# Two more units of the score maxima ahead of a fused attention loop, two fewer in its first steps

### Which function is being tuned?

```python
x = x + 0.5 * ffn(layernorm(x))
x = x + attn(layernorm(x))
x = x + 0.5 * ffn(layernorm(x))

def ffn(x):                       # hidden 384, weights integers times 1/127
    return (silu(x @ w_gate.T) * (x @ w_up.T)) @ w_down.T

def attn(z):                      # z: (1, 2048, 128), 16 heads of 64
    q = z @ wq @ fcq_w + fcq_b
    k = z @ wk @ fck_w + fck_b
    v = z @ wv @ fcv_w + fcv_b
    scores = einsum('bihd,bjhd->bhij', q, k) / sqrt(64)
    out = einsum('bhij,bjhd->bihd', softmax(scores), v)
    return out.reshape(b, n, 1024) @ fco_w + fco_b
```

### What was edited?

The unit lists of TensorE and VectorE ahead of the loop get two more units, numbers 24 and 25 (units 8 and 9 of block 1), behind the scores of step 1 on TensorE. The loop then starts at unit 26, and only steps 2 and 3 have a third unit instead of steps 2 to 5. The number of units done at the start of step 6 stays 36, and the step from which the tail's order applies stays 52.

```diff
--- before.py
+++ after.py
@@ -54,7 +54,7 @@
 SPLIT = (1, 2)
 H_RING = 4
 UNITS = TPB * NTB
-AHEAD = 24
+AHEAD = 26
 WARMING = 28
 WARM_STEP = 7
 WARM_END = 13
@@ -66,7 +66,7 @@
 MAX_BANKS = 3
 UNITS_PER_STEP = 2
 EARLY = 2
-CATCH_UP = 4
+CATCH_UP = 2
 SHIFT_STAGES = 5
 STAGES_PER_UNIT = 2
 HEAD_COLUMNS = EMBED + 2
@@ -97,7 +97,7 @@
     *maxima(0, 4, 5), "T1 2", *maxima(0, 5, 6), "qp 1", *maxima(0, 6, 7), "K 2", "V 1", "T1 3", *maxima(0, 7, 8),
     "qp 4", *maxima(0, 8, 10), "K 3", *maxima(0, 10, 11), "qp 2", "V 3", *maxima(0, 11, 12), "qp 7",
     *maxima(0, 12, 13), "qp 5", *maxima(0, 13, 15), "V 2", *maxima(0, 15, 16), "G 0", *maxima(1, 0, 1), "G 1",
-    *maxima(1, 1, 2), "nm 0", "qp 6", *maxima(1, 2, 4), "scores 0", *maxima(1, 4, 8), "scores 1")
+    *maxima(1, 1, 2), "nm 0", "qp 6", *maxima(1, 2, 4), "scores 0", *maxima(1, 4, 8), "scores 1", *maxima(1, 8, 10))
 SCALAR_BEFORE = each(
     "norm0 0", "cast 0", "T0 0", "cast 1", "H0 0", "cast 2", "T0 1", "cast 3", "H0 1", "H0 2", "norm0 2", "H0 3",
     "H0 4", "norm0 3", "T0 2", "H0 5", "HP0 3", "MH 0", "HP0 4", "HP0 5", "T0 3", "H0 6", "wvS 0", "H0 7", "HP0 6",
@@ -109,7 +109,7 @@
     "tallest 0", "T0 2", "H0 5", "tallest 1", "D0 0", "ln1 0", "H0 6", "H0 7", "T0 3", "ranges 0", "H0 8", "D0 1",
     "ln1 1", "H0 9", "scales 0", "H0 10", "H0 11", "D0 2", "ln1 2", "K 0", "qp 0", "D0 3", *maxima(0, 0, 1), "ln1 3",
     *maxima(0, 1, 3), "K 1", *maxima(0, 3, 5), "norm1 3", "c 0", *maxima(0, 5, 7), "K 2", *maxima(0, 7, 11), "K 3",
-    *maxima(0, 11, 16), "shift 0", *maxima(1, 0, 2), "nm 0", *maxima(1, 2, 8))
+    *maxima(0, 11, 16), "shift 0", *maxima(1, 0, 2), "nm 0", *maxima(1, 2, 10))
 POOL_BEFORE = each(
     "ln0 0", "ln0 1", "bk 0", "ln0 2", "ln0 3", "bv_fo 0", "HP0 3", "HP0 4", "HP0 5", "ln1 0", "HP0 6", "ranges 0",
     "HP0 7", "HP0 8", "ln1 1", "norm1 1", "values 0", "ln1 2", "X1 0", "ln1 3", "X1 1", "X1 2", "qp 1", "X1 3",
```

### What did one profiled run look like?

The page is one execution under the profiler, slowest core; times in us unless marked ns, Lnnn a source line. Parts: engine busy times, 40 slices in busy tenths (PEclk is TensorE's granted clock), DMA queues, the critical chain, the costliest instruction groups (busy, mean ns, idle before and its releaser), DMA issues.

```text
span 205.0 us, 6008 instructions; the slowest of 8 cores (204.1 to 205.0 us)
## 1 busy us (share of the span) xinstructions
PE 195.8 (96%) x2397; PEld 133.8 (65%) x2397; DVE 155.1 (76%) x343; ACT 173.6 (85%) x239; POOL 160.4 (78%) x140
## 2 busy tenths in 40 slices
PE   7999999999989999999999999999999989999793
PEld 7975775755633566666666666666666657777692
DVE  2379985899999966866876786696686678889643
ACT  2359999599879999999989989989999997997611
POOL 7669889958979999999999999999999994000010
PEclk9999999999999999999999999999999999999999
DMA  5991000111100000000000000000000000000000
GB/s 139 250 200 18 3 2 5 26 26 41 45 19 0 5 3 0 3 4 0 5 0 3 0 4 3 0 3 0 3 2 5 3 0 4 3 0 5 3 0 26
DMA packets 11357, 4.41 MB, mean 22 GB/s; under 512 B 6849, under 2 KB 11074, under 8 KB 11330
## 3 DMA queue, kind: packets, MB, share of 16 engines
q1 hardware_dynamic: 10770, 3.51, 8.3%
q10 hardware_dynamic: 560, 0.52, 1.1%
HBM read 3.10 MB, written 0.13 MB: 16 GB/s over the span
## 4 chain that ended last, share of the span: by engine, by line
PE 78%; DVE 15%; issue 3%; ACT 3%; POOL 0%; DVEq 0%; POOLq 0%
PE banks L1252 12%; PE banks L1253 12%; PE banks L1092 12%; PE banks L1319 7%; PE banks L1323 7%; PE banks L1321 6%; PE banks L1331 6%; DVE pm L874 5%; PE banks L1139 4%; PE banks L1085 4%; PE banks L1074 2%; DVE Pl L986 1%; ACT work L762 1%; DVE KK L870 1%; ACT Ph L752 1%
## 5 line engine op out<-in xcount | busy, mean ns | idle before, releaser
L559 POOL TENSOR_TENSOR Pl<-work,Ph 128x1024 f16<-128x1024 f32 x52 | 108.7, 2127 | 0.9 <-ACT work L762 0.9
L874 DVE TENSOR_REDUCE pm<-banks 128x1 f32<-128x512 f32 x128 | 86.6, 689 | 25.9 <-PE banks L1092 25.3
L762 ACT ACTIVATE work<-banks,scales 128x1024 f32<-128x1024 f32 x63 | 69.7, 1112 | 1.3 <-PE banks L1253 1.3
L752 ACT ACTIVATE Ph<-banks,scales 128x1024 f16<-128x1024 f32 x59 | 65.9, 1117 | 5.4 <-PE banks L1253 5.2
L1319 PE MATMUL banks<-TT,Ph 128*128 128x65 f16 x512 | 57.7, 192 | 0.8 <-DVE fo_u L997 0.6
L1323 PE MATMUL banks<-TT,Pl 128*128 128x65 f16 x512 | 57.8, 194 | 0.0
L1321 PE MATMUL banks<-TT,Ph 128*128 128x64 f16 x512 | 57.6, 191 | 0.0
L1321 PEld LDWEIGHTS banks<-TT,Ph 128*128 128x128 f16 x512 | 47.2, 97 | 12.0
L1319 PEld LDWEIGHTS banks<-TT,Ph 128*128 128x128 f16 x512 | 48.1, 98 | 7.7 <-DVE fo_u L997 1.2
L1252 PE MATMUL banks<-QQ,KK 128*128 128x512 f16 x128 | 48.4, 378 | 0.9 <-ACT work L762 0.5
L1253 PE MATMUL banks<-QL,K 66*128 66x512 f16 x128 | 48.6, 380 | 0.0
(11 more groups left out here) (157 smaller groups left out, 254.8 us busy)
## 6 DMA issues: line engine op xcount, KB each, us to landing
X<-in_z SPq DMA_DIRECT2D x3, 256.0 KB, 7.0
fo_u<-in_fco SPq DMA_DIRECT2D x1, 512.0 KB
QQ<-QQ SPq DMA_DIRECT2D x16, 32.0 KB, 1.9
QL<-shift_parts SPq DMA_DIRECT2D x28, 0.5 KB, 2.0
fqT<-in_fcq SPq DMA_DIRECT2D x1, 260.0 KB, 4.7
fkT<-in_fck SPq DMA_DIRECT2D x2, 128.0 KB, 4.5
fvT<-in_fcv SPq DMA_DIRECT2D x2, 128.0 KB, 6.1
K<-KK SPq DMA_DIRECT2D x4, 64.0 KB, 2.0
```

The costliest lines, as they stand in the source:

```text
L559: nc.gpsimd.tensor_tensor(Pl[:, t % RING, :], Pf[:, t % FULL_RING, :], Ph[:, t % RING, :], ALU.subtract).then_inc(lo_ready, 1)
L752: nc.scalar.activation(Ph[:, t % RING, :].rearrange("p (k q) -> p k q", k=KPS), scores, ACT.Exp, scale=scales[:, 2:3])
L762: nc.scalar.activation(Pf[:, t % FULL_RING, :].rearrange("p (k q) -> p k q", k=KPS), scores, ACT.Exp, scale=scales[:, 2:3]).then_inc(exp_d ...
L874: return nc.vector.reduce_max(pm[:, block_ % 2, tile, chunk:chunk + 1], full, AXX)
```

### What were the times without the change?

| | value |
|---|---|
| time, median of 3 runs | 207.32 us (206.9 to 207.33) |
| profiled execution | 207.05 us, span 205.0 us |
| span of the cores | 204.1 to 205.0 us |
| granted TensorE clock | 0.999 to 1.000 |
| PE busy | 195.8 us (96%) |
| DVE busy | 155.1 us (76%) |
| ACT busy | 173.6 us (85%) |
| POOL busy | 160.4 us (78%) |
| chain that ended last | PE 78%, DVE 15%, issue 3%, ACT 3% |

### What was predicted before the run?

Behind the first steps TensorE was taken to set the pace, above 0.9 busy through nearly every slice. The sum was 207.32 - 0.38 = 206.94 us; the prediction was 206.95 us, range 206.5 to 207.5.

### Faster or slower?

The kernel needs nearly the same time, 0.2% less.

With two more units ahead of the loop the kernel takes 206.70 us (206.47 to 207.09, 20 runs) against 207.19 us (206.87 to 207.37, 20 runs) before: ratio 0.998, 95% interval 0.9974 to 0.9986. That is a gain of 0.2%: 0.41 us by the ratio (0.29 to 0.54 by its interval), 0.49 us between the medians.

A forecast was written before the change was run, and what follows sets the result against it.

The forecast's parts named there:

- Two tiles of 0.22 us off TensorE's loop: Units 24 and 25 fill TensorE's wait ending at 61.28 us at no cost; steps 4 and 5 each issue one tile less.
- the 0.35 to 0.43 us that it put on step 6: Claim that step 6 of the loop starts 0.35 to 0.43 us earlier, the gain then riding on TensorE.
- The shift stages 0.6 us sooner: Behind unit 31: VectorE's eight reductions end at about 66.8 us, not 67.51, so these stages and the waiting tile come 0.6 us sooner.
- the stand: VectorE's 0.34 us idle between four reductions ending at 61.81 us and eight more; with two tiles ready it goes on at once.
- The third tile of step 2 waits until 63.8 us: Counter-effect: this tile waits for a reduction behind two others, until about 63.8 us instead of 62.9.
- Step 3's scores were to start 0.7 us later: Counter-effect after the blocked step 2: step 3's score matmuls on TensorE start 0.7 us later.
- ScalarE was to slip 0.2 us: ScalarE may slip 0.2 us after step 3's later scores, made up at 2.00 us a step against TensorE's 2.03.
- The strongest way to slower, ScalarE late by a blocked step 2: Blocked step 2 delays ScalarE and the tail loses about 0.5 us, giving 207.8 us; slower overall was given 0.16.
- The tail: VectorE's 2.03 us subtraction hardly takes effect earlier, but its 0.39 us stand for ScalarE just suffices to keep 0.4 us.

### Why was the prediction right?

**The time.** 206.95 us was forecast, 0.37 us under the median of the first 3 runs of the kernel before (207.32 us); measured were 206.70 us against 207.19, and a ratio of 0.998, a gain of 0.41 us. The gain lies on the bound of 0.2%, as forecast: 0.44 had been given to a gain over it and 0.40 to a time within it.

**The main cause.** The gain was 0.41 us at step 6 of the loop, because VectorE's reduction of unit 31 (the last unit of the second block, since counting starts at 0) and the five small operations behind it that compute the block's shift came earlier. Counted from the loop's first score matmul, these shift operations start at 8.68 us instead of 9.50, and the tile (a unit's score matmul) in step 5 that waits for the next reduction goes out at 10.29 us (68.39 - 58.10) instead of 11.12 (69.16 - 58.04). Of those 0.83 us, 0.42 are owed again, since more of step 5 now lies behind that tile: 1.61 us from it to step 6 (70.00 - 68.39) instead of 1.19 (70.35 - 69.16). The remainder is 0.41 us. A second reduction of one unit, added to the changed kernel, moved the shift, step 6 and the last operation by 0.60 us each and brought the time to 1.0008 of the kernel before; 0.43 us of additional matmuls in the same place moved none of the three by more than 0.01 us (ratio 0.9981).

**Two tiles of 0.22 us off TensorE's loop.** The prediction put this beside VectorE's earlier shift and gave no order between them. The size, 0.43 us, is close to the gain, but it is not the cause. With one unit moved and unit 31's tile still issued in front of step 4's scores, step 6 came at 11.91 us, the whole gain. With two units moved and that tile behind those scores it came at 12.09, 0.19 us of it lost. The prediction did not see that the place of this tile against step 4's scores mattered. So the 0.35 to 0.43 us that it put on step 6, which it worked out from no one path, held in part by luck: the upper end is the length of the two tiles, and the time at which the waiting tile could go out moved by almost twice that, 0.83 us.

**The shift stages 0.6 us sooner.** Measured 0.82 us. The prediction's own rows give 0.7 (67.5 - 66.8), not 0.6, so its subtraction was a little off. From the first of the twelve reductions to the end of the last, VectorE took 8.18 us before (67.51 - 59.33) and takes 7.36 now. It lost 0.34 us in its stand before the last eight, and those took 5.36 us where 8 of the 12 now take about 4.9 (7.36 / 12 x 8), because the tiles of units 30 and 31 stood behind step 4's scores, which started only at 65.30 us, right behind ScalarE's work on step 2. With two units moved but unit 31's tile put behind those scores again, 0.18 us of the 0.82 were lost (8.86 us from the first score matmul instead of 8.68). The prediction named the stand, not this second part. The term was sized too small; the work that lies behind the waiting tile, 0.42 us, was not in the sum as a term.

**The third tile of step 2 waits until 63.8 us.** It went out at 63.72, behind a stand of 0.90 us. Step 3's scores were to start 0.7 us later; they started 0.60 us later (63.95 - 58.10 against 63.29 - 58.04). ScalarE was to slip 0.2 us; it started step 3's exponentials at 65.24 us, 7.14 us behind the first score matmul, against 7.07 before (65.11 - 58.04): 0.07 us. Its later stands are those of before from the second block on.

**The strongest way to slower, ScalarE late by a blocked step 2.** It did not come about with two units moved. With four it did: the tile in step 2 waited, ScalarE stood 1.29 us before that step's exponentials, and the kernel took 1.0017 of the time before. So the mechanism is real, and it shows when four units are moved; three were not tried.

**The tail.** Near the end of the loop VectorE takes over from GpSimd the subtraction of the two exponentials. Forecast was that the first of these subtractions, begun sooner, would end hardly sooner, and that the 0.39 us for which VectorE then stood would just cover it. The subtraction went from 2.03 to 2.46 us, ending at 172.71 instead of 172.63 (start plus length; 114.61 and 114.59 from the first score matmul), the stand of 0.39 us vanished, and the last operation was 0.40 us earlier. The stand was used up, as forecast; what a larger gain ahead of the tail would have been worth was not tried.

### What carries over to other kernels?

Moving work into an idle stretch is worth what it makes earlier in the queue that is waited for later, not the length of the moved work: find the operation that the next stall waits for, here one reduction and the five small operations behind it, and count the queue up to it. In a queue worked off in order the place of a producer's tile against a neighbour that waits for a third engine is worth as much as the number of tiles (0.18 us here, by one place). Each tile ahead also queues its consumer in front of the loop's first ones, so the same kind of move turned from 0.2% faster to 0.17% slower between two and four units.

### What did the runs show of the hardware?

In these traces a VectorE subtraction with two operands in SBUF, begun while GpSimd's last subtraction of the same kind still ran, ended 1.08 or 1.09 us behind GpSimd's end, whenever it began. GpSimd's and VectorE's timelines of the kernel after:

```profile
148.55 23.08 POOL L559 TENSOR_TENSOR Pl<-work,Ph 128x1024 f16<-128x1024 f32 x11
170.25 2.46 DVE L986 TENSOR_TENSOR Pl<-work,Ph 128x1024 f16<-128x1024 f32 x1
```

and of the kernel with four units ahead:

```profile
149.69 23.04 POOL L559 TENSOR_TENSOR Pl<-work,Ph 128x1024 f16<-128x1024 f32 x11
170.98 2.84 DVE L986 TENSOR_TENSOR Pl<-work,Ph 128x1024 f16<-128x1024 f32 x1
```

By start plus length GpSimd ends at 171.63 and 172.73 us, VectorE at 172.71 and 173.82: 1.08 and 1.09 us later, where the operation by itself takes 1.23 us. In the kernel before, VectorE's ended at 172.63 us (170.60 + 2.03) and GpSimd's at 171.55 (156.89 + 14.66): 1.08 us as well. So by estimate (1.23 - 1.08) VectorE got only about 0.15 us worth of its work done in overlaps of 0.95 to 1.75 us. The Trainium skill, GPSIMD Engine Reference, section Specifications, says that GpSimd's SBUF interfaces are shared with VectorE, with contention for VectorE instructions that have two SBUF inputs; these rows agree. Here the delay falls on VectorE: GpSimd's last subtraction took 2.12 us before and 2.18 us after, as long as the two in front of it in the same trace. VectorE's reductions from PSUM, which run beside GpSimd's subtractions through the loop, keep their length: 0.69 us each with GpSimd busy, 0.68 us in the kernel before at 60.53 us, where GpSimd stood.
